# A decoder kernel: weight loads lent to the stage before, moved behind the moves of the row maxima, and the router's matmuls spread over four units

## The diff under test

In a0's last batch the loads of f0 are no longer all asked for in slot 0, ahead of the move of the second group's maxima (slot 4): both sets of gate and up weights follow that move, and x and the down weights follow the move of the third group (slot 14). In a1's last batch the router's weights and x go to slot 5, the first round of expert weights to slot 7, the second to slot 15. In f1 the router's 24 matmuls, all in unit 9 before, are made six at a time in units 7 to 10, one tile of 128 tokens each; the transposes of x come one unit sooner (units 5 and 6), the exponential and the routing one later (unit 10), the turn of the combination weights one later (unit 14). For the first batch of f1 the logits are still one block, lent to a1.

```diff
-    def load_first(sp):
+    def load_set(sp, s):
         sp.wait_ge(before.signals["read"], before.signals["read_count"])
-        for s in range(SETS):
-            cols = slice(s * SET, (s + 1) * SET)
-            sp.dma_start(raw[0][:, :, cols], load_weight_rows(w_gate[:, cols])).then_inc(w_in[s], 16)
-            sp.dma_start(raw[1][:, :, cols], load_weight_rows(w_up[:, cols])).then_inc(w_in[s], 16)
+        cols = slice(s * SET, (s + 1) * SET)
+        sp.dma_start(raw[0][:, :, cols], load_weight_rows(w_gate[:, cols])).then_inc(w_in[s], 16)
+        sp.dma_start(raw[1][:, :, cols], load_weight_rows(w_up[:, cols])).then_inc(w_in[s], 16)
+
+    def load_first_x(sp):
         sp.dma_start(x_in[:], batch_rows(x_dram, 0)).then_inc(x_loaded, 16)
+
+    def load_down(sp):
         sp.dma_start(raw_down[:], w_down.rearrange("(s p j) n -> p s j n", s=SETS, j=FOUR)).then_inc(down_in, 16)
...
-    early = {("sync", 0): [load_first]}
+    early = {("sync", 5): [lambda sp: load_set(sp, 0)], ("sync", 8): [lambda sp: load_set(sp, 1)],
+             ("sync", 15): [load_first_x, load_down]}
...
-    TURN_AT, LOGITS_AT, COMB_AT = 6, 9, 13
+    TURN_AT, LOGITS_AT, COMB_AT = 5, 7, 14
...
         sp.dma_start(x_in[:], batch_rows(x_dram, 0)).then_inc(x_loaded, 16)
-        for i in range(RAW):
-            load_weights(sp, i)
...
-                    if i == LOGITS_AT:
+                    if i == LOGITS_AT + TT - 1:
                         scalar_logits(act, n + 1)
...
-                    if i == LOGITS_AT:
+                    if i == LOGITS_AT + TT - 1:
                         route(dve, n + 1)
...
-    def tensor_logits(pe, m, par):
+    def tensor_logits(pe, m, par, tiles=range(TT)):
         pe.wait_ge(xT_lo, (m + 1) * HC)
-        for t in range(TT):
+        for t in tiles:
...
-        last.then_inc(logits_psum, 1)
+        if t == TT - 1:
+            last.then_inc(logits_psum, 1)
...
-                    if i == LOGITS_AT:
-                        tensor_logits(pe, n + 1, 1 - par)
+                    if LOGITS_AT <= i < LOGITS_AT + TT:
+                        tensor_logits(pe, n + 1, 1 - par, (i - LOGITS_AT,))
...
-    early = {("sync", 0): [load_first], ("sync", 38): [comb_first],
+    early = {("sync", 5): [load_first], ("sync", 7): [lambda sp: load_weights(sp, 0)],
+             ("sync", 15): [lambda sp: load_weights(sp, 1)], ("sync", 38): [comb_first],
```

## The computation

```python
x = layernorm(x + attention(x, W_qkv, b_qkv, W_dense, b_dense))       # 16 heads of 16, causal
x = layernorm(x + sparse_ffn(x, w_gate, w_up, w_down))                # silu(x@g) * (x@u), 2 of 4 kept, @ d
x = layernorm(x + shared_attention(x, Wq, Wk, Wv, Wo))                # 16 query heads, 4 key heads
# mixture of experts: 16 routed experts and 2 shared ones, inner width 128
router_logits = h @ gate_w.T
routing_weights = sigmoid(router_logits)
topk_w, topk_idx = top_k(routing_weights, 8)
topk_w = topk_w / (sum(topk_w) + 1e-06) * 2.5
comb = scatter(topk_idx, topk_w)
routed = einsum('eth,te->th', (silu(h @ Wg[e]) * (h @ Wu[e])) @ Wd[e], comb)
x = layernorm(x + shared + routed)
```

## The kernel as it stood

| | before |
|---|---|
| median of 3 runs | 1854.1 us (1845.92 to 1856.95) |
| the profiled execution | 1850.93 us, span 1849.2 us |
| TensorE matmul busy | 1733.0 us, 94% |
| VectorE, ScalarE, GpSimd busy | 1156.4, 882.6, 549.6 us |
| mean granted TensorE clock | 0.952 of full speed |
| loads for f0 lent to a0: gate and up weights, down weights, x | 4 of 512 KB, one of 1024 KB, one of 512 KB |
| loads for f1 lent to a1: router, x, two rounds of weights | 16 KB, 512 KB, 6 of 256 KB |
| router matmuls in f1 | 24 per batch, 128x16 out |

### One profiled run, no edit

The page is one execution under the profiler, slowest core; times in us unless marked ns, Lnnn a source line. Parts: engine busy times, 40 slices in busy tenths (PEclk is TensorE's granted clock), DMA queues, the critical chain, the costliest instruction groups (busy, mean ns, idle before and its releaser), DMA issues.

```text
span 1849.2 us, 34128 instructions
## 1 busy us (share of the span) xinstructions
PE 1733.0 (94%) x11314; PEld 1312.1 (71%) x11314; DVE 1156.4 (63%) x3577; ACT 882.6 (48%) x1556; POOL 549.6 (30%) x698
## 2 busy tenths in 40 slices
PE   5999999987999999689989999889999999999997
PEld 3566566654788878556656665578888888888886
DVE  4788788875677777778878887255333434333332
ACT  1566666663444343256656666343433333333332
POOL 2123233344233342412222223123232323323232
PEclk8799999997999999789999999789999999999999
DMA  4334333340111221322333322342131112123110
GB/s 121 82 94 106 92 97 97 85 140 24 46 36 34 68 66 35 87 76 77 91 86 88 88 77 71 114 137 76 69 116 70 70 59 69 60 69 115 59 69 12
DMA packets 106222, 144.46 MB, mean 78 GB/s; under 512 B 10969, under 2 KB 74409, under 8 KB 106025
## 3 DMA queue, kind: packets, MB, share of 16 engines
q1 hardware_dynamic: 106056, 142.37, 26.4%
HBM read 79.32 MB, written 17.04 MB: 52 GB/s over the span
## 4 chain that ended last, share of the span: by engine, by line
PE 73%; DVE 10%; issue 5%; ACT 4%; DMA 3%; SPq 2%; POOL 2%; DVEq 0%; ACTq 0%; POOLq 0%
PE f_out L1908 11%; PE f_gate L1897 10%; PE f_up L1897 10%; PE a_t L1009 9%; PE a_work L923 9%; PE a_o L1026 8%; PE a_s L997 3%; PE f_out L1491 3%; SPq L555 2%; DVE a_masked L844 2%; PE a_misc L1045 2%; PE f_gate L1458 2%; PE f_up L1458 2%; PE a_misc L1038 1%; PE f_misc L1883 1%
## 5 line engine op out<-in xcount | busy, mean ns | idle before, releaser
L844 DVE CUSTOM_DVE_ANT_0 a_masked<-a_s,key_mask 128x512 bf16<-128x512 f32 (+3 forms) x1024 | 453.5, 486 | 109.1 <-PE a_s L997 101.4
L743 ACT ACTIVATE a_probs<-a_t 128x512 f32<-128x512 f32 x640 | 359.3, 594 | 209.3 <-PE a_t L1009 205.5
L644 POOL TENSOR_SCALAR_AFFINE_SELECT a_probs<-a_probs 128x256 f32<-128x256 f32 (+1 forms) x384 | 174.3, 486 | 594.3 <-ACT a_probs L743 594.3
L997 PE MATMUL a_s<-a_k_stack,a_q_stack 64*128 64x512 f32 (+3 forms) x1024 | 307.2, 383 | 19.9 <-DMA a_k_stack<-a_pk_hi 10.1
L1703 POOL TENSOR_TENSOR f_hT_lo<-f_hidden,f_hT_hi 128x512 fp32r<-128x512 f32 x144 | 185.5, 1288 | 443.0 <-ACT f_hT_hi L1753 443.0
L1009 PE MATMUL a_t<-a_q_stack,a_k_stack 64*128 64x512 f32 (+3 forms) x1024 | 280.7, 368 | 15.1 <-issue 5.3
L1009 PEld LDWEIGHTS a_t<-a_q_stack,a_k_stack 64*128 64x128 f32 x1024 | 161.7, 192 | 173.1 <-ACT a_probs L743 89.2
L1840 DVE TENSOR_TENSOR f_silu<-f_silu,f_comb_rows 128x512 f32<-128x512 f32 x128 | 93.8, 733 | 243.2 <-ACT f_silu L1750 243.1
L1753 ACT ACTIVATE f_hT_hi<-f_hidden 128x512 fp32r<-128x512 f32 x144 | 91.1, 633 | 254.8 <-DVE f_hidden L1847 252.0
L1026 PE MATMUL a_o<-a_probs,a_v_ones 128*32 128x512 f32 (+3 forms) x2048 | 188.0, 465 | 12.4 <-POOL a_probs L644 12.4
L997 PEld LDWEIGHTS a_s<-a_k_stack,a_q_stack 64*128 64x128 f32 x1024 | 169.3, 196 | 39.9 <-DVE a_row_max L844 22.9
(11 more groups left out here) (195 smaller groups left out, 3452.6 us busy)
## 6 DMA issues: line engine op xcount, KB each, us to landing
f_comb_rows<-comb_rows SPq DMA_DIRECT2D x64, 512.0 KB, 5.4
a_q_stack<-a_pk_hi SPq DMA_DIRECT2D x128, 128.0 KB, 2.7
a_q_stack<-a_pk_lo SPq DMA_DIRECT2D x64, 128.0 KB, 2.7
a_k_stack<-a_pk_hi SPq DMA_DIRECT2D x64, 128.0 KB, 2.7
stream<-a_normed SPq DMA_DIRECT2D x16, 512.0 KB, 2.9
f_x_in<-stream SPq DMA_DIRECT2D x16, 512.0 KB, 4.8
f_x_res<-stream SPq DMA_DIRECT2D x16, 512.0 KB, 3.9
a_x_in<-_attn_hidden_states_dram SPq DMA_DIRECT2D x8, 512.0 KB, 4.0
```

The costliest lines, as they stand in the source:

```text
L644: return nc.gpsimd.affine_select(out=blocks, in_=blocks, compare_op=ALU.is_ge, fill=0.0, base=0, pattern=[[0, count], [1, P]], channel_mul ...
L743: nc.scalar.activation(probs[g % 2][:, pair, unit, :], t_bank[u % 2][:], ACT.Exp, scale=SCALE).then_inc(exp_done, 1)
L844: last = nc.vector.tensor_tensor_reduce(masked[u % 2][:, col:col + keys], s_bank[u % 2][:, col:col + keys], k.key_mask[:, S - keys:], 1.0, ...
L997: last = nc.tensor.matmul(s_bank[u % 2][:, col:col + keys], q[:, qt * P:(qt + 1) * P], key[:, 0:keys], start=i == 0, stop=True, skip_group ...
```

## Forecast, written ahead of the run

TensorE was taken to bound the kernel, by a wait in attention and clock drops in the busy expert stage. Gains of 5.8 + 0.3 + 5.3, about 11 us, led from 1854.1 to 1843 us, 1833 to 1853 in 8 of 10 cases.

## Measured

Run time went down by 0.55%.

The changed kernel takes 1839.93 us (median of 20 runs, 1831.31 to 1851.67) against 1848.77 us before (20 runs, 1844.96 to 1862.41). The ratio is 0.9945 with a 95% interval of 0.9925 to 0.9964 (the two medians alone give 0.9952, the two means 0.9942, so the gain is 9 to 11 us). The first three runs of before, with a median of 1854.1 us, had lain 5 us high. The profiled execution of the changed kernel took 1837.47 us (span 1835.7 us, mean granted clock 0.962), that of before 1850.93 us.

The account below looks back on a forecast made before the run.

Parts of the forecast that it names:

- The 11 us foreseen: Whole kernel: gains of 5.8, 0.3 and 5.3 us, about 11 us, from 1854.1 to 1843 us.
- The wait on the move: First attention stage's last batch: key scores' 3.3 us idle and 2.5 us half-speed loss should go, 5.8 us.
- The step that failed: First attention stage's last batch: GpSimd has idle time before its following masks, so nothing gives the 5.8 us back.
- the half-speed term: First attention stage's last batch: 5 us at granted clock 0.50 after the wait should go, 2.5 us.
- The same wait in the second attention stage: Second attention stage: the same wait on the move is only 0.3 us, counted as gain.
- The router block and the clock: Expert stage: four of seven router blocks followed by a clock drop, 1.7 us each, 6.8 us saved.
- groups of six would cost none: Expert stage: groups of six narrow matmuls should be too short a pause for a clock drop, as the transposes are.
- The changes from narrow to wide matmuls: Expert stage: first wide pair takes 0.54 us against 0.47; three more changes in seven batches cost about 1.5 us.
- the 5.3 us foreseen: Expert stage's net gain: 6.8 us of clock less about 1.5 us for narrow-to-wide changes.
- The forecast's slow case: Expert stage drops in every batch, seven at 1.7 us, up to two each; later-loaded weights delay casts and masks: about 1862 us.

## Afterwards

### Why the prediction was right, and where its terms were off

**The main cause.** The changed kernel takes 0.9945 of the time (0.9925 to 0.9964; medians 1848.77 and 1839.93 us) for two reasons of about the same size: the key scores of one group no longer wait for a small move behind 3.5 MB of loads (about 4 us), and the router's 24 narrow matmuls no longer stand in one block, behind which TensorE's clock fell to half (1.2 of 2.4 GHz) in four or five of seven batches at a loss of 1.7 us each (about 8 us, of which some 3 were taken back by longer pauses at the loop's return). The 11 us foreseen compare with 8.8 measured, and the 1843 us foreseen with 1839.9. Part of that closeness is luck: the three runs of before that the forecast started from lay 5.3 us above the later median, and the gain was set 2.3 us too high, which takes nearly half of that back.

**The wait on the move.** Foreseen: 3.3 us of idle time and 2.5 us of half-speed work, 5.8 us, with nothing giving it back. The wait and the half-speed stretch behind it stand in all five traces with the loads in front and in none of the five with the loads moved. But the time from the turn of that group's row maxima to the next stage's first gate matmul fell only from 64.1 to 60.8 us in the pair of traces, and from a median of 64.8 us (64.1 to 67.9) in the five traces with the loads in front to 60.8 us in the four with the loads behind and nothing else moved there: 3.3 to 4 us.

The step that failed is the one that said nothing gives the gain back, because GpSimd had idle time before its following masks. Up to the turn of the fourth group's maxima, 27.0 us before and 22.6 after, 4.4 us were gained: TensorE's idle time fell by 2.5 us and not by 3.3, since it now stood 0.55 and 0.25 us for masks, and its busy time fell from 23.2 to 21.3 us, so the half-speed term was 1.9 us and not 2.5.

From there on GpSimd sets the pace in both kernels. It has the reciprocal root of the normalization and three lent casts of 4.02 us to do before the masks of the last group, and these released TensorE 13.8 us after that turn before and 13.9 after, so what TensorE saves between that turn and these masks doesn't count. The wait itself was 4.8 us before and 6.3 after, but that is no measure of what was given back: in two other kernels with the loads in front it was 6.3 us too, and in the kernel before TensorE had worked its last 3.4 us ahead of this wait at half speed. With the casts of the down weights moved behind these masks in the changed kernel, the wait was 3.4 us and the last part 57.8 us, 3.0 us shorter. The last 1.1 us between 4.4 and 3.3 stay open; three of the other four traces with the loads in front took 38.0 us from the fourth turn on, against 37.1 in the kernel before and 38.2 in the changed one.

**The same wait in the second attention stage.** Foreseen: 0.3 us. With its loads in front the wait was between nothing and 0.7 us in six traces (0.1 in the kernel before), with them moved there was none in four. This small term held.

**The router block and the clock.** Foreseen: four of seven router blocks cost 1.7 us each, as the clock drops behind them, and groups of six would cost none. That step held. Of the blocks of 24, 18 of 28 were followed by a drop, in four traces (4, 5, 5 and 4), whether it stood in unit 9 or 10; a batch with one is 80.9 us long, one without 79.3, so 1.6 us each. Spread, there was none behind full-speed work: in one of four such traces a group was followed by one, and there TensorE had just stood idle for 1.2 us. With the matmuls doubled all seven blocks of 48 brought a drop, of mostly 3.4 us lost, that began while the block still ran, and none of the seven sets of groups of twelve did; the kernel with the block took 1890.95 us (1.0186 to 1.0236 of before), with the groups 1875.34 (1.0113 to 1.0178), with the same matmuls and in spite of the later turn of the combination weights, which costs time (below). So the row of narrow matmuls is what lowers the clock, not the idle time of the engine, which by the profile was busy for all of the 5 us around it, nor the place in the batch. The Trainium skill's "TensorE: Matmul & The Clock Gate", section "The HAM clock gate", has the gate at half or full rate by how busy the array has recently been, seen in a window that runs freely and isn't tied to the kernel. The trace agrees with the two levels (pairs of 0.62 and 1.04 us), and with blocks of 24 that bring a drop in some batches and not in others; no run here shows the window itself.

**The changes from narrow to wide matmuls.** Foreseen: 1.5 us of loss. A first wide pair does take 0.55 us instead of 0.47, but batches without a drop are 79.3 us long both spread and in a block (79.26 us from first gate matmul to first gate matmul, at the same places of the stage), so the changes cost nothing that the batch shows. The term was wrong, and by luck it stood in for half of the one that was missing.

**The term that was missing.** The sum put the turn of the combination weights one unit later at nothing, without a reason. It moves 2 MB of combination rows up to the point where TensorE's loop over pairs of batches goes back to its start, and TensorE pauses there twice: 0.7 to 1.1 us in the four traces with the turn in unit 13, and 1.1 to 3.0 us in the six with the turn in unit 14. Put back to 13 in the changed kernel, the pauses were 1.0 and 0.8 us and the ratio to before 0.9909 (0.989 to 0.9927); moved to 14 alone in the kernel before, they were 1.8 and 2.3 us and two more drops of the clock followed them. The expert stage took:

| from f1's first gate matmul to the end, us | turn in unit 13 | turn in unit 14 |
|---|---|---|
| 24 router matmuls in a block | 663.3, 663.1 | 666.9, 665.4 |
| spread, six each in four units | 655.4 | 660.7, 657.4, 658.6 |

Spreading is worth 7 to 8 us down either column and the later turn costs about 3 us along either row. The change took both, 663.2 to 658.9 us on average, 4.3 us. That is less than the 5.3 us foreseen, made up of a larger gain and a loss that had not been seen.

**The other way.** The forecast's slow case, a drop in every batch and the wait given back in full, was put at 1862 us. By its own prices that is one drop in each batch; with two in each it would have been about 1873. None of it came.

### What to carry to other kernels

Small urgent transfers go on a queue ahead of large ones that are needed later; then look at what the engine that arrives sooner waits for next, here the masks behind lent casts, because that sets what the gain is worth (moving the casts gave another 3.0 us). Narrow matmuls, which count as busy time in a profile, are best strewn among wide ones in small groups; after each block look at the granted clock of the next few microseconds and count over all batches, since one batch in three showed nothing. When one step of a batch is moved, follow the transfers that it starts to the end of the loop's body.

### What the hardware showed that had not been expected

TensorE pauses where its loop goes back, with no semaphore behind it, and how long depends on the DMA traffic in front of it: 0.7 to 1.1 us (eight pauses) when the DMA engines' busy share in the 4 us ahead of it was 0.02 to 0.08, and 1.06 to 3.0 us (twelve pauses, median near 2.4) when loads ran up to it, at shares of 0.61 to 0.86. At six of the longer ones the clock fell as well, at up to another 1.6 us each. The DMA packets of the traces show what the pause waits for. Each time a packet of 16 KB on the queue that the profile lists as q8 instruction ends shortly ahead of TensorE's next matmul, 1.6 to 1.8 us in 19 of the 20 pauses and 2.0 us in the other. In the eight short pauses that packet had ended 0.6 to 1.0 us before TensorE stopped; in the twelve longer ones it ended between 0.6 us before and 1.3 us after (in the changed kernel's second, 1.28 us after, for a pause of 2.97 us). The Trainium skill's "Runtime: NRT & Kernel Launch", section "Instruction fetch mechanics", says that a sequencer fetches its instructions by DMA and that a taken branch out of the fetched window stalls until they are there. The traces agree: the packets are there, and the pause is as long as they are late. The other idle stretch of this kind, 5.2 to 5.4 us in the second attention stage, came in three of ten traces, with the loads in front and with them moved; two such packets ended within each of them. It is part of why runs of one kernel lie 17 to 20 us apart.
